# Second layer: the next batch's channel mixing spread over the third and fourth sheet of heads; shift rows copied ahead of the reload

### What does this kernel compute?

```python
def channel_mixing(x, W_r, W_k, W_v, mu_r, mu_k):
    x_prev = jnp.concatenate([jnp.zeros((B, 1, C), x.dtype), x[:, :-1, :]], axis=1)
    xr = mu_r * x + (1.0 - mu_r) * x_prev
    xk = mu_k * x + (1.0 - mu_k) * x_prev
    r = jax.nn.sigmoid(jnp.einsum('btc,dc->btd', xr, W_r))
    k = jnp.einsum('btc,dc->btd', xk, W_k)
    k_act = jnp.square(jax.nn.relu(k))
    return r * jnp.einsum('btc,dc->btd', k_act, W_v)

xn = layernorm(x)
x = x + attention(xn) + channel_mixing(xn)
```

### What was edited?

The mixing of batch b was done in pass b, all in the first sheet: `r_rows` at unit 1, `k_rows` at unit 2, `kv_rows` at unit 6. It is now done in pass b-1: `k_rows` in two halves at units 2 and 4 of the third sheet, `r_rows` in four pieces at its units 5, 6, 8 and 9, `kv_rows` in two pieces at units 0 and 2 of the fourth. The first batch keeps the old places. Activations and DVE's `gate_kv` move accordingly; `gate_residual` stays in pass b, after the row maxima of number 1 in place of number 11. The waits for W5 and W6 follow the new order. In the sync engine's queue, the shift rows of the next batch come before the first half of the reload instead of after it.

```diff
@@ sync engine, body2
                 if within(b + 2):
                     store_parts2(b + 2)
-                    load_half(b + 2, 0)
                 if within(b + 1):
                     shift_rows(b + 1, 0)
                 if within(b + 2):
+                    load_half(b + 2, 0)
                     load_half(b + 2, 1)
@@ ScalarE, body2
-                        if at == (0, 3) and core:
+                        if at == (0, 3) and b.less(L2 + 1):
                             tanh_r(b)
-                        if at == (0, 4) and core:
+                        if at == (0, 4) and b.less(L2 + 1):
+                            relu_k(b)
                             square_k(b)
...
+                        if at == (2, 6) and after:
+                            relu_k(b + 1)
+                        if at == (2, 7) and after:
+                            square_k(b + 1)
                         if at == (2, 8) and after:
                             shift_high(b + 1, 0)
+                        if at == (3, 1) and after:
+                            tanh_r(b + 1)
@@ VectorE, body2
-                    if m == 10 and core:
+                    if m == 10 and b.less(L2 + 1):
                         gate_kv(b)
-                    if m == 11 and core:
+                    if m == (11 if b.less(L2 + 1) else 1) and core:
                         gate_residual(b)
...
+                    if m == 37 and after:
+                        gate_kv(b + 1)
@@ TensorE
+            def k_rows(n, i):
+                if i == 0:
+                    if n.less(L2 + 1) or within(n + 1):
+                        pe.wait_ge(res_part, (n + 1).at(2, 1 - 2 * L2))
+                    else:
+                        pe.wait_ge(v2_sb, n.at(1, 1 - L2))
+                    pe.wait_ge(setup2, 10)
+                c = i * T // 2
+                pe.matmul(W5[:, c:c + T // 2], wmix[:, 3, :], xnT[n.p][:, 1 + c:1 + c + T // 2], start=True, stop=False)
+                ins = pe.matmul(W5[:, c:c + T // 2], wmix[:, 2, :], xnT[n.p][:, c:c + T // 2], start=False, stop=True)
+                if i == 1:
+                    ins.then_inc(k_ps, 1)
...
-                        if where == (0, 1) and core:
-                            r_rows(b)
-                        if where == (0, 2) and core:
-                            k_rows(b)
+                        if where == (0, 1) and b.less(L2 + 1):
+                            for j in range(J):
+                                r_rows(b, j)
+                        if where == (0, 2) and b.less(L2 + 1):
+                            for i in range(2):
+                                k_rows(b, i)
-                        if where == (0, 6) and core:
+                        if where == (0, 6) and b.less(L2 + 1):
                             kv_rows(b)
...
+                        if where in ((2, 2), (2, 4)) and after:
+                            k_rows(b + 1, u // 2 - 1)
+                        if where in ((2, 5), (2, 6), (2, 8), (2, 9)) and after:
+                            r_rows(b + 1, (5, 6, 8, 9).index(u))
+                        if where in ((3, 0), (3, 2)) and after:
+                            kv_rows(b + 1, range(u, u + 2))
```

More of the change, by code:

```diff
@@ L883, in exp_scores, with relu_k, square_k @@
                 nc.scalar.activation(P[s % 2][:, u, :], bank[k % 2][:, :], ACT.Exp, scale=float(DH) ** -0.5).then_inc(s_sb, 1)
-            def square_k(n):
+            def relu_k(n):
                 act.wait_ge(k_ps, n.at(1, 1 - L2))
                 nc.scalar.activation(hr[0][:, :], W5[:, :], ACT.Relu).then_inc(k_relu, 1)
+            def square_k(n):
                 act.wait_ge(k_relu, n.at(1, 1 - L2))
@@ L1546, in turn_xn @@
                     pe.wait_ge(r_tanh, (n + -2).at(1, 1 - L2))
+                    if within(n + -4):
+                        pe.wait_ge(yT_sb, (n + -4).at(1, 1))
                 for j in range(J):
@@ L1809, in v_rows @@
                     pe.wait_ge(gated, n.at(1, -L2))
+                    if within(n + -3):
+                        pe.wait_ge(out_ready, (n + -2).at(1, -L2))
                 else:
@@ L1865, in turn_y2 @@
                 pe.wait_ge(y_ready, n.at(1, 1))
[L1866 to L1869, removed]
+                if within(n + 2):
+                    pe.wait_ge(r_tanh, (n + 2).at(1, 1 - L2))
                 else:
@@ L1877, in project_out2 @@
                 pe.wait_ge(yT_sb, n.at(1, 1))
[L1878 to L1883, removed]
+                if within(n + 2):
+                    pe.wait_ge(gated, (n + 2).at(1, 1 - L2))
                 else:
@@ L1888, in project_out2 @@
                 ins.then_inc(proj2_ps, 1)
[L1890 to L1911, removed]
@@ L1913, in kv_rows @@
-            def kv_rows(n):
+            def k_rows(n, i):
[10 more added lines that the diff above has]
+                    ins.then_inc(k_ps, 1)
@@ new lines, in r_rows @@
+            def r_rows(n, j):
+                if j == 0:
+                    if n.less(L2 + 1):
+                        pe.wait_ge(ey_sb, NTILES)
+                    elif within(n + 1):
+                        pe.wait_ge(res_part, (n + 1).at(2, 2 - 2 * L2))
+                    else:
+                        pe.wait_ge(yT_sb, (n + -3).at(1, 1))
+                    pe.wait_ge(setup2, 10)
+                for shift_ in (1, 0):
+                    ins = pe.matmul(W6[:, j * 128:(j + 1) * 128], xnT[n.p][:, shift_ + j * 128:shift_ + (j + 1) * 128], wmix[:, shift_, :],
+                                    start=(shift_ == 1), stop=(shift_ == 0))
+                if j == J - 1:
+                    ins.then_inc(r_ps, 1)
@@ L1914, in kv_rows @@
+            def kv_rows(n, js=range(J)):
                 pe.wait_ge(k_sq, n.at(1, 1 - L2))
-                for j in range(J):
+                for j in js:
                     ins = pe.matmul(W5[:, j * 128:(j + 1) * 128], hr[1][:, j * 128:(j + 1) * 128], wrkv[:, 2, :], start=True, stop=True)
-                ins.then_inc(kv_ps, 1)
+                if js[-1] == J - 1:
+                    ins.then_inc(kv_ps, 1)
             def tile(t):
```

### What does the profiler show before the change?

One profiled execution on the slowest core, in us unless ns is written; L12 is line 12 of the kernel. 1 busy time (PEld: TensorE's weight loads), 2 busy tenths in 40 slices (PEclk: granted clock), 3 DMA queues, 4 the chain that ended last, 5 costly groups with the idle time before them and its releaser, 6 DMA issues.

```text
span 1716.5 us, 36991 instructions
## 1 busy us (share of the span) xinstructions
PE 1501.0 (87%) x13600; PEld 993.3 (58%) x13600; DVE 1234.1 (72%) x2698; ACT 838.6 (49%) x1597; POOL 719.4 (42%) x1095
## 2 busy tenths in 40 slices
PE   2699999999999579998996899999999999999994
PEld 0467767766767379998884344444444444444442
DVE  2688888888887564446565688878878788888651
ACT  1244444444444123433332566656666666666572
POOL 2556756656656211153114124434444434442123
PEclk9699999999999879999997899999999999999996
DMA  3011111111111256675874424344444433433300
GB/s 101 26 39 39 51 33 43 52 32 44 53 33 31 62 170 206 214 242 177 240 202 93 89 59 91 86 76 100 100 94 98 93 76 88 93 82 56 77 8 13
DMA packets 117036, 152.88 MB, mean 89 GB/s; under 512 B 28788, under 2 KB 81652, under 8 KB 112244
## 3 DMA queue, kind: packets, MB, share of 16 engines
q1 hardware_dynamic: 103944, 120.25, 28.3%
q0 software_dynamic: 12928, 30.43, 5.9%
HBM read 109.01 MB, written 41.09 MB: 87 GB/s over the span
## 4 chain that ended last, share of the span: by engine, by line
PE 57%; DVE 24%; DMA 7%; issue 5%; POOL 2%; ACT 2%; SPq 2%; POOLq 0%; DVEq 0%; ACTq 0%
PE bank L1796 8%; PE bank L1787 7%; PE bank L1665 6%; DMA QT<-shift 6%; DVE nmax L1360 6%; PE bank L1835 5%; PE bank L1860 5%; PE bank L1717 3%; PE bank L1645 3%; PE bank L1682 2%; PE bank L1622 2%; PE bank L1909 2%; PE bank L1564 2%; DVE xn L999 2%; PE bank L1565 2%
## 5 line engine op out<-in xcount | busy, mean ns | idle before, releaser
L1360 DVE TENSOR_REDUCE nmax<-bank 128x1 f32<-128x512 f32 (+3 forms) x704 | 430.0, 632 | 122.6 <-PE bank L1835 116.7
L883 ACT ACTIVATE P<-bank 128x512 f32<-128x512 f32 x640 | 371.8, 600 | 293.8 <-PE bank L1860 293.0
L1835 PE MATMUL bank<-KT,QT 76*128 76x512 bf16 (+3 forms) x1024 | 256.1, 306 | 42.4 <-DVE nmax L1360 38.6
L1860 PE MATMUL bank<-QT,KT 78*128 78x512 bf16 (+3 forms) x1024 | 247.3, 304 | 28.2 <-DMA QT<-shift 16.9
L591 POOL TENSOR_TENSOR P<-P,early_w 128x512 f32<-128x512 f32 x128 | 160.6, 1280 | 140.4 <-ACT P L797 139.7
L1835 PEld LDWEIGHTS bank<-KT,QT 76*128 76x128 bf16 x1024 | 87.4, 97 | 214.5 <-DVE nmax L1360 143.6
L1665 PE MATMUL bank<-P,V 128*32 128x512 f32 (+3 forms) x2048 | 195.9, 456 | 0.0
L851 ACT ACTIVATE hr<-bank 128x512 f32<-128x512 f32 x144 | 86.0, 597 | 184.8 <-PE bank L1787 176.1
L1330 DVE TENSOR_TENSOR hT<-hr 128x512 f32<-128x512 f32 x144 | 99.3, 692 | 93.7 <-ACT hr L851 93.4
L620 POOL DMA_DIRECT2D ys_d<-P x72 | 52.7, 732 | 263.7 <-DVE P L1336 252.8
L1860 PEld LDWEIGHTS bank<-QT,KT 78*128 78x128 bf16 x1024 | 98.1, 99 | 104.3 <-ACT P L883 35.0
(11 more groups left out here) (223 smaller groups left out, 2551.7 us busy)
## 6 DMA issues: line engine op xcount, KB each, us to landing
P<-in_fc SPq DMA_DIRECT2D x72, 256.0 KB
P<-in_proj SPq DMA_DIRECT2D x72, 256.0 KB
QT<-parts_d SPq DMA_DIRECT2D x96, 192.0 KB
parts_d<-parts SPq DMA_DIRECT2D x32, 384.0 KB, 2.7
P<-xs_d SPq DMA_DIRECT2D x72, 128.0 KB, 2.8
ys_d<-P POOLq DMA_DIRECT2D x72, 128.0 KB, 3.2
KT<-parts_d SPq DMA_DIRECT2D x64, 128.0 KB
KT<-parts_d SPq DMA_DIRECT2D x32, 192.0 KB
```

What stands on the lines that cost most here:

```text
L883: nc.scalar.activation(P[s % 2][:, u, :], bank[k % 2][:, :], ACT.Exp, scale=float(DH) ** -0.5).then_inc(s_sb, 1)
L1360: nc.vector.tensor_reduce(nmax[:, j, h:h + nh], max_bank(n, k)[:, 0:nh * w].rearrange("p (h w) -> p h w", h=nh), AX.X, ALU.max, negate=Tru ...
L1835: ins = pe.matmul(max_bank(n, k)[:, i * w:(i + 1) * w], QT[n.p][0:MROWS, h, j * 128:(j + 1) * 128], KT[n.p][0:MROWS, h, 0:w], start=True, ...
L1860: ins = pe.matmul(bank[k % 2][:, c:c + n], KT[b.p][0:SROWS, h, 128 * kb:128 * kb + 128], QT[b.p][0:SROWS, h, 128 * kb:T], start=True, stop ...
```

### How long did it take before?

| | |
|---|---|
| time, median of 3 | 1716.49 us |
| the profiled execution, its time | 1718.53 us |
| its span | 1716.5 us |
| PE busy | 1501.0 us (87%) |
| DVE busy | 1234.1 us (72%) |
| ACT busy | 838.6 us (49%) |
| chain that ended last | PE 57%, DVE 24%, DMA 7% |
| of it, DMA QT<-shift | 6% |

### What happened to the run time?

Change in run time: +0.37%.

| | before | after |
|---|---|---|
| time, median of 42 runs each | 1716.11 us | 1723.43 us |
| lowest to highest | 1707.39 to 1728.84 us | 1717.26 to 1728.84 us |
| ratio to before, 95% interval | | 1.0037 [1.0027, 1.0047] |
| the profiled execution, its span | 1716.5 us | 1720.7 us |

The kernel became slower, by 7.3 us. The prediction was 1697 us, with a range of 1680 to 1713 us.

What follows compares the result with a forecast made beforehand. PE and DVE were taken to set the pace in turn. Gains of 7 us (spreading), 14 (queue) and 1 (clock) sum to 22, rounded down to 20 for new waits: 1697 us, range 1680 to 1713 us.

Steps and rivals of the forecast that it cites:

- The granted clock dips after such a stall in some batches, which adds perhaps 1 us: Start of passes: clock dips after PE's stall for the shift rows; removing the stall gains perhaps 1 us.
- gives back less than PE sheds: First two sheets: DVE, with 19.3 us of work, becomes the limit; about 5 us gained of PE's 5.2.
- The first two sheets were to give back about 5 us and the last two to grow by 4.4 us: Mixing spread over sheets: last two become PE-bound, growing 4.4 us or more; net 0.5 us a batch taken, 7 over 15.
- The change removes no arithmetic: Mixing on PE, together about 5.2 us a batch, only moves from the first sheet to the third and fourth.
- the sure part: Sync queue: shift rows issued ahead of the reload's first half end PE's idling at pass starts, 16.9 us; 14 taken.
- The strongest way to a slower kernel: First sheet: later reload makes PE wait at its fifth unit, DVE's load idles PE besides; 1722 us. Slower by over 0.3%: 0.10.

### Why was the prediction wrong?

The forecast was 20 us faster; the kernel became 7.3 us slower (1723.43 against 1716.11 us, ratio 1.0037). The main cause: with the channel mixing gone from the first sheet (the first of the four groups of heads in a batch's pass), VectorE sets that sheet's pace (busy 11.49 of 11.63 us) and leaves TensorE idle 1.4 to 1.5 us in two gaps; after them the granted clock fell to half in eight of 12 passes, in seven of them for 10.2 us, and such a pass takes 50.0 us in place of 46.7. With 2.1 us of useless products laid into those gaps and nothing else changed, the kernel took 1704.38 us: 19 us of the time are the clock's.

Three steps between measured kernels lead to the outcome (7.1 us; the 0.3 us to 7.3 are the difference between two medians of the kernel before). They are taken in this order; in another order the queue's part would be smaller, as told below.

| step | us |
|---|---|
| kernel before | 1716.37 |
| shift rows ahead of the reload alone: 1692.54 | -24 |
| mixing moved as well, gaps filled: 1704.38 | +12 |
| gaps left open: 1723.43 | +19 |

Step by step:

- **"The granted clock dips after such a stall in some batches, which adds perhaps 1 us" (the step that failed).** The prediction put the clock at 1 us of gain, as something that only the wait for the shift rows costs, and put it at nothing for the first sheet, which was about to lose 5.2 us of TensorE work by its own sum. It said itself that VectorE would be the limit there, stopped at "gives back less than PE sheds", and did not ask what the waiting TensorE's clock would do. The falls came at the new place, worth +19 us. The Trainium skill, in "TensorE: Matmul & The Clock Gate", section "A second HAM failure mode: psum-queue depth-cycling", describes TensorE that idles briefly but often between groups of matmuls and sees its clock swing between the levels; the trace agrees, since the gaps right ahead of a fall of 10.2 us were only 0.83 and 0.65 us.

- **The first two sheets were to give back about 5 us and the last two to grow by 4.4 us, for a net of 0 to 1.5 us a batch, or 7 us in all (the second step that failed).** Without a fall, the first two gave 2.5 us (26.1 to 23.6 us) and the last two grew by 2.6 (20.5 to 23.1 us). The net is 0.1 us slower against the kernel before, and 0.5 us slower against the kernel with the queue's order alone (46.7 and 46.2 us). What failed is adding two sheets before asking for the limit. All of the moved work left the first sheet, where VectorE was already busy 9.9 of 12.9 us in the window that the prediction read, so that sheet could give back 3.0 us at most. It gave 2.3, and the second sheet, where TensorE's own work stayed (busy 11.6 us before, 11.3 after), 0.2. VectorE's work in the two was also not the 19.3 us of the sum but 20.4 (11.5 and 8.9).

- **"The change removes no arithmetic", so TensorE's work was taken to stay the same.** The arithmetic stays, its price doesn't. The two products of k, cut in halves, took 31.6 us for 13 batches (392 and 378 ns for 256 columns, four of each a batch), 2.4 us each batch; whole they took 24.5 us for 12 batches (591 and 592 ns for 512 columns, two of each a batch), 2.0 us. These 0.4 us may be most of the 0.5 us above, but that isn't shown: no kernel had whole products at the new place, and TensorE's modelled busy time in an undisturbed pass was 43.2 us after the change and 44.1 before. Of the +12 us of the table, the traces of its two kernels, which are 14.7 us apart, show two parts. The 13 passes after the first hold 9.1 us, of which 2.3 are the one fall of the clock that is left. The first pass, which now makes two batches' mixing, holds 4.7 us, and its stretches at half clock grew from 19.3 to 26.2 us.

- **The shift rows ahead of the reload were "the sure part", taken at 14 us and 1 us for the clock.** Right in kind and too small: alone it gave 24 us, since falls of the clock behind the stall went as well (first sheets of 15.2 to 16.4 us came back to 13.9). But it was not independent of the other part. With the mixing moved and the old order in the queue, the wait was 2.2 us in all, as the rows then had more time (9.5 us from issue to the start of the pass that was read, 8.2 before); there the queue's order is worth some 3 us (1726.17 and 1723.43 us), and most of what was called sure was not there to be gained.

- **The strongest way to a slower kernel that was named** was a wait for the reload in the first sheet, with VectorE's load beside it: 1722 us. The number is nearly the measured one, by luck: its terms, 1.2 us in each of 15 batches, give 1734 us, or 1720 with the queue's 14 us taken off. TensorE waited for KT from DRAM twice in the whole layer, 1.8 us in all; one of these waits, of 0.97 us, stands ahead of a fall of 3.4 us. VectorE's part was right as a place, without the clock that made its price.

Not settled: why the clock fell in eight of the 12 passes and not in the other four, whose gaps are the same to 0.1 us. In two passes whose slice with the gaps looks alike (TensorE busy 1.26 and 1.38 of 2.50 us) it went on at 0.50 in the one and at 1.00 in the other.

### What carries over to other kernels?

When work leaves a stretch of an engine, write down the next limit of that very stretch, not of a pass. If TensorE becomes the one that waits there, price the clock too: short gaps at the other engine's pace cost 19 us here through the clock, and useless matmuls laid into them won it back. Moving work between stretches gives back, in each, only what the next limit there allows. Two parts of a change that remove the same wait must not both be credited with it; the small part alone (three lines of the queue's order) was the better kernel by 31 us.

### What did the runs show of the hardware?

- Gaps of 0.83 and 0.65 us, with 0.6 us of matmuls between them, stood right ahead of a fall of the granted clock to its lower level (0.50, 1.2 GHz) for 10.2 us, and with the gaps filled seven of eight falls went; in the kernel before, a single stall of 1.84 us for the shift rows was followed by two slices of 2.5 us at 0.66.
- The clock stayed at 0.50 while PE was busy 2.50 of 2.50 us in three slices in a row, so a full engine did not bring it back at once.
- Part of a fall hides where TensorE was not the limit: 10.2 us at half speed, 5.1 us of lost work, made a pass 3.3 us longer (46.7 to 50.0 us).
- Two copies of 8 KB issued behind the eight copies of a reload in the same queue, from 1261.18 us on, released TensorE only at 1270.06 us. The Trainium skill, in "DMA: Bandwidth & Descriptors", section "Queues, rings and completion order", says that each DMA engine consumes a ring's descriptors in order; the runs fit that, since moving that issue ahead of the reload took all 16.9 us of the wait away. They don't separate it from the 3 us by which the rows are also issued earlier (the reload's eight issues took from 1258.12 to 1261.09 us).
